# A four-stage transformer kernel on one core: the scan stage's next sequence prepared in half-steps, with more of its elementwise work on GpSimd

## The chip, the cores and the metric

The program runs on one core of one Trainium2 chip. The metric is the time of one execution on the device, in microseconds (us). The engines are named as in the profile: PE (TensorE, matmuls and transposes), DVE (VectorE), ACT (ScalarE), POOL (GpSimd), SP (SyncE, which here only issues DMAs). Each has its own instruction stream, taken in order; they meet at semaphores.

## The reference

Two layers with gates: a selective scan over a context, a mixture of experts, an attention, and a gated network with a Hadamard transform. Only the first is touched:

```python
x = jnp.einsum('ed,bld->bel', in_proj_w, hidden_states)
u = jax.nn.silu(causal_conv(x, conv_w) + conv_b[None, :, None])    # 4 taps
x_dbl = jnp.einsum('ke,bel->bkl', x_proj_w, u)                     # dt_lo, B, C
delta = jax.nn.softplus(dt_proj_w @ dt_lo + dt_proj_b[None, :, None])
# for every t:  state = state * exp(delta * A) + (delta * u) * B;  y = sum_n state * C
y = (y + D[None, :, None] * u) * jax.nn.silu(z)                    # z = layernorm(x)
x = x + jnp.tanh(g_xattn[0]) * swapaxes(y, 1, 2)
```

There are 4 sequences of 512 positions, 512 channels (4 tiles of 128) and 16 state indices n.

## The kernel before

`scan_block` holds the first layer; `moe_block` and `ffn_block` follow, each starting when the one ahead has stored its result. In the scan, channels lie on partitions and positions along the free dimension. The four sequences b run one after the other, each in 16 **steps**, one for a state index n, and a step has two **half-steps** j of two channel tiles. For a half-step:

- POOL multiplies du = delta * u with a row of B, spread over the partitions (`drive_of`, L243), into a ring of four drives;
- ACT makes exp(delta * A) for two tiles (`decay_of`, L353) in one of two PSUM buffers: the decay of half-step k waits until the scan of half-step k - 2 is over;
- DVE runs the recurrence over 2 x 512 positions (`scan_of`, L446), written (n, j) below, and then two adds of the step before (`add_of`, L457): tiles 0 and 1 of step n - 1 behind the scan (n, 0), tiles 2 and 3 behind (n, 1).

PE turns each state to put positions on partitions (`turn_state`, L558; four 128x128 transposes for a position tile), since C is a per-position factor then. Turned tiles go to two PSUM banks that take turns in the order of the turns; `bank_free` makes each turn wait until the tile two places ahead of it was read. State tiles are read by DVE's adds. Two other kinds share the banks: four tiles of the normalised x, which become z (`turn_z`, one behind each of the steps 7 to 10), copied out by ACT (`z_of`, L339), and the four tiles of D * u, the start of the output sum, called **skip** (`turn_skip`), copied out by ACT into `acc` (`init_of`, L333).

While sequence b runs, sequence b + 1 is prepared between its steps: the convolution on PE (`conv_of`, a tap is two matmuls of 512 columns), u = Silu (`u_of`), the x-projection with B and C (`xproj_of`, `cT_of`, `proj_of`), dt (`dt_of`), and the softplus. The softplus is max(v, 0) + log(1 + e) with e = exp(-|v|), and a correction of the rounding in 1 + e: DVE makes (1 + e) - 1 (`lost_of`, L422, "rounding" below), the difference to e (L425), and later the sum of all parts (`delta_of`, L431); POOL adds Relu and Ln (`sum_of`, L229) after step 12, and makes du (`du_of`, L235) after the last drive. At the end of a sequence DVE multiplies `acc` with Silu(z) (L464) and adds the gated product to x (L467), in `x1_of` behind step 0 of the next sequence. SP stores that, and loads x and the rows of B in five pieces (`spread_b`).

The order of everything is written out by hand in the loops of each engine; nothing reorders it. The functions follow with the line numbers of the profile.

Of the kernel before, what the change touches and what calls it, by code (L numbers as in the profile page):

```python
# [40 lines left out]
def scan_block(nc, w, x, ctx_t, x1, b_rows):  # L41
# [4 lines left out]

    UNITS = 2
    RING = 4
    GROUPS = LT * (NS + 2)
    Z_AFTER = 7  # L50
    ROWS = (2, 4, 8, 12, NS)
    with ExitStack() as stack:
# [42 lines left out]
        w_in = sp_y[:, 0:CT, :]  # L95
        tap_rows = sp_l
# [3 lines left out]
        consts = sem("consts")  # L100
        filled = sem("filled")
# [5 lines left out]
        tanh_done = sem("tanh_done")  # L107
        ctx_in = sem("ctx_in")
        x_in = [sem("x_in_even"), sem("x_in_odd")]
# [11 lines left out]
        dt_done = sem("dt_done")  # L121
        relu_done = sem("relu_done")
# [3 lines left out]
        sum_done = sem("sum_done")  # L126
# [13 lines left out]
        x1_out = [sem("x1_out_even"), sem("x1_out_odd")]  # L140
        CONSTS = 8
# [5 lines left out]
        def group(b, n, i):  # L147

            return GROUPS * b + LT * (n + 1) + i + min(max(n - Z_AFTER, 0), LT)

        def z_group(b, j):
            return group(b, Z_AFTER + j, LT - 1) + 1

        def bank_free(eng, g):

            if g < 2:
                return
            b, at = divmod(g - 2, GROUPS)
            for j in range(LT):
                if g - 2 == z_group(b, j):  # L160
                    eng.wait_ge(z_done, LT * b + j + 1)
                    return
            if at < LT:
                eng.wait_ge(init_done, LT * b + at + 1)
                return
            past = sum(z_group(b, j) < g - 2 for j in range(LT))
            eng.wait_ge(add_done, LT * NS * b + at - LT - past + 1)

        @block.sync
        def _(sp):  # L170
# [7 lines left out]
            def load_x(b):  # L178
                if b >= 2:
                    sp.wait_ge(x1_out[b % 2], 16 * (b // 2))  # L180
                sp.dma_start(xs[:, b % 2], x[b].rearrange("(t p) d -> p t d", p=P)).then_inc(x_in[b % 2], 16)
# [13 lines left out]
            load_ctx(0)  # L195
            sp.dma_start(tap_rows[:], w["conv_w"].partition_broadcast(P)).then_inc(consts, 16)
            for dst, src in ((ident[:], "ident"), (w_x[:], "w_x"), (w_dt[:], "w_dt"), (cols[:], "scan_cols"),
                             (a_log[:], "a_log")):
                sp.dma_start(dst, w[src]).then_inc(consts, 16)
# [1819 lines left out]
```

## Time and profile before

| | us |
|---|---|
| median of 3 runs (lowest to highest) | 1593.8 (1592.4 to 1594.9) |
| the profiled execution, its own time | 1593.4 |
| its span, first to last instruction | 1591.6 |
| first scan of sequences 0, 1, 2, 3 | 58.9, 194.2, 337.9, 481.1 |
| last scan of the stage | 601.7 |
| store of the last sequence issued | 614.6 |
| busy over the span: PE, DVE, ACT, POOL | 1259.4, 1011.6, 549.1, 580.8 |
| granted TensorE clock, mean over the span | 0.85 of full speed |

The scan stage is the first 615 us or so. A row of a timeline gives the start, the duration and the engine of an instruction or of several alike (x4), and in brackets how long the engine was idle ahead of it and which instruction ended that. Instructions on one engine overlap a little: the distance from start to start is what one costs in a full stream. A row of waits gives the total, the number of times and the longest.

### The profile page before, as it was taken

The page shows a single profiled execution, that of the slowest core. Times are in us where ns is not written, and L with a number is a line of the kernel's source. Part 1 is how long each engine was busy: PE and PEld are TensorE (multiplying, and loading weights), DVE is VectorE, ACT ScalarE, POOL GpSimd, SP SyncE. Part 2 cuts the span into 40 slices and gives each one's busy share as a digit, 9 for nine tenths or more (in the row PEclk, how much of TensorE's full clock was granted, in tenths as well). Part 3 has the DMA queues.
Part 4 walks back from the last instruction along what each step waited for, and adds up shares of the span by engine and source line. Part 5 has one row for each costly group of instructions (what it writes and reads, how often), then busy time and mean ns, then how long its engine had stood idle before and what let it go on. Part 6 is the DMA issues. An engine that isn't in the chain of part 4 may idle for free. (4 is left out here: it accounts for less than half of the span.)

```text
span 1591.6 us, 18414 instructions
## 1 busy us (share of the span) xinstructions
PE 1259.4 (79%) x6338; PEld 693.8 (44%) x6339; DVE 1011.6 (64%) x1376; ACT 549.1 (35%) x897; POOL 580.8 (36%) x371
## 2 busy tenths in 40 slices
PE   6668667667834562799588956899999999999998
PEld 2335334333533452343466723344434443544443
DVE  3898899799889996865366646654554335333222
ACT  3655545634563451344244423242213011301000
POOL 0673856576565760658578520200200010000000
PEclk8787778688755555898799977899999999999999
DMA  5102011110200004647566553321220012000000
GB/s 186 47 14 81 27 53 37 58 53 27 81 27 27 1 1 147 218 133 151 163 201 186 165 184 102 115 67 53 80 66 1 1 53 67 1 1 27 1 1 27
DMA packets 49144, 116.52 MB, mean 73 GB/s; under 512 B 8126, under 2 KB 9356, under 8 KB 47280
## 3 DMA queue, kind: packets, MB, share of 16 engines
q1 hardware_dynamic: 40064, 88.55, 16.8%
q0 software_dynamic: 9008, 27.02, 6.2%
q8 instruction: 43, 0.70, 0.2%
q14 instruction: 29, 0.24, 0.0%
HBM read 84.16 MB, written 31.40 MB: 73 GB/s over the span
## 5 line engine op out<-in xcount | busy, mean ns | idle before, releaser
L243 POOL TENSOR_TENSOR s_drive<-s_du,s_b_all 128x1024 f32<-128x1024 f32 x128 | 300.9, 2370 | 99.1 <-DVE s_state L446 95.2
L558 PE MATMUL scan_turned<-s_ident,s_state 128*128 128x128 f32 x1024 | 210.5, 364 | 151.7 <-DVE s_acc L457 150.2
L446 DVE TENSOR_TENSOR_SCAN s_state<-scan_decay,s_drive 128x1024 f32<-128x1024 f32 x128 | 291.3, 2276 | 23.0 <-POOL s_drive L243 22.5
L558 PEld LDWEIGHTS scan_turned<-s_ident,s_state 128*128 128x128 f32 x1024 | 163.0, 189 | 226.9 <-DVE s_state L446 194.7
L353 ACT ACTIVATE scan_decay<-s_delta,s_a_neg 128x511 f32<-128x511 f32 x256 | 166.0, 682 | 225.1 <-DVE s_state L446 221.5
L1888 PE MATMUL ffn_g<-f_xt,f_wg 128*128 128x512 f16 x768 | 180.3, 385 | 13.0 <-DVE f_hid L1763 11.6
L457 DVE SCALAR_TENSOR_TENSOR s_acc<-scan_turned,s_c_col,s_acc 128x512 f32<-128x512 f32 x256 | 177.6, 731 | 19.0 <-PE scan_turned L558 18.5
L1763 DVE SCALAR_TENSOR_TENSOR f_hid<-ffn_u,f_sg 128x512 f32<-128x512 f32 x64 | 44.2, 690 | 227.9 <-PE ffn_u L1888 227.9
L1888 PE MATMUL ffn_u<-f_xt,f_wl 128*128 128x512 f16 x768 | 176.7, 380 | 0.0
L1897 PE MATMUL ffn_out<-f_wo,f_h 128*128 128x512 f16 x768 | 175.6, 379 | 1.4 <-DVE f_wo L1693 1.4
L1577 POOL TENSOR_TENSOR f_rstd<-f_var_eps,f_half 128x4 f32<-128x4 f32 x8 | 8.2, 1024 | 396.0 <-DVE f_var_eps L1716 396.0
L1643 ACT ACTIVATE f_sg<-ffn_g 128x512 f32<-128x512 f32 x64 | 38.2, 597 | 321.7 <-PE ffn_g L1888 321.7
L1888 PEld LDWEIGHTS ffn_g<-f_xt,f_wg 128*128 128x128 f16 x768 | 75.1, 99 | 107.2 <-DVE f_hid L1763 11.8
L1897 PEld LDWEIGHTS ffn_out<-f_wo,f_h 128*128 128x128 f16 x768 | 75.1, 98 | 92.6 <-DVE f_wo L1693 2.2
L1888 PEld LDWEIGHTS ffn_u<-f_xt,f_wl 128*128 128x128 f16 x768 | 75.4, 98 | 91.6 <-issue 1.7
L527 PE MATMUL scan_work<-s_ctx_pad,s_w_tap 128*128 128x512 f32 x192 | 103.0, 669 | 2.0 <-ACT s_u L279 2.0
L893 POOL TENSOR_TENSOR m_mix<-m_mix 128x512 f32<-128x512 f32 x64 | 82.0, 1305 | 22.3 <-DMA m_mix<-w_out 21.3
L1327 PE MATMUL moe_out<-m_dn,m_h 128*128 x234 | 87.8, 383 | 1.6 <-DVE m_xs L1192 0.9
L1327 PE MATMUL moe_up<-m_xt,m_up 128*128 128x128 f16 x936 | 87.1, 224 | 0.0
L1327 PEld LDWEIGHTS moe_up<-m_xt,m_up 128*128 x936 | 70.9, 100 | 19.2 <-issue 1.0
L229 POOL TENSOR_TENSOR s_sp_r<-s_sp_r,s_sp_l 128x512 f32<-128x512 f32 x16 | 31.0, 1962 | 88.9 <-ACT s_sp_l L318 88.9
L1280 PE MATMUL moe_out<-m_dn,m_h 128*128 128x512 f16 x192 | 50.4, 419 | 9.6 <-DVE m_h L1130 9.6
(214 smaller groups left out, 1613.9 us busy)
## 6 DMA issues: line engine op xcount, KB each, us to landing
s_b_all<-b_rows_scratch SPq DMA_DIRECT2D x12, 1024.0 KB, 6.3
expert_out_scratch<-m_xs SPq DMA_DIRECT2D x39, 256.0 KB
m_raw_up<-w_up SPq DMA_DIRECT2D x10, 512.0 KB, 6.9
m_raw_dn<-w_down SPq DMA_DIRECT2D x10, 512.0 KB, 7.7
s_xs<-x SPq DMA_DIRECT2D x4, 1024.0 KB, 5.7
s_b_all<-b_rows_scratch SPq DMA_DIRECT2D x8, 512.0 KB, 4.8
x_scratch<-s_xs SPq DMA_DIRECT2D x4, 1024.0 KB, 4.3
m_xs<-x_scratch SPq DMA_DIRECT2D x4, 1024.0 KB, 11.4
```

The source lines that it names most:

```text
L243: nc.gpsimd.tensor_tensor(drive[:, k % RING], du[:, 2 * j:2 * j + 2, :], b_all[:, n, :].unsqueeze(1).broadcast_to([P, 2, L]), ALU.mult).th ...
L353: nc.scalar.activation(decay[k % 2][:, h, 1:], delta[:, b % 2, e, 1:], ACT.Exp, scale=a_neg[:, e, n:n + 1])\
L446: nc.vector.tensor_tensor_scan(dst, by, add, 0.0, ALU.mult, ALU.add).then_inc(scan_done, 1)
L457: nc.vector.scalar_tensor_tensor(acc[:, i, :], turned[group(b, n, i) % 2][:], c_col[:, b % 2, i, 48 + n:49 + n], acc[:, i, :], ALU.mult, A ...
L527: mm = nc.tensor.matmul(work[e % 2][:], w_tap[:, k, c, e * P:(e + 1) * P], ctx_pad[:, c, k:k + L], start=(k == 0 and c == 0), stop=(k == T ...
L558: mm = nc.tensor.transpose(dst[:, e * P:(e + 1) * P], src(e), ident[:])
L893: nc.gpsimd.tensor_tensor(dst[:, :, half_of, :], src[:, :, 0, :], src[:, :, 1, :], op).then_inc(mixed, 1)
L1280: mm = nc.tensor.matmul(bank_out[i][:], h16[:, g % 2, hh, i * P:(i + 1) * P], dn[:, wh, NE * 2 + g % ST, :], start=False, stop=(g % ST == ...
L1327: return nc.tensor.matmul(dst, lhs, rhs, start=start, stop=stop)
L1763: nc.vector.scalar_tensor_tensor(hid[:, side, :], bank_u[:], 1.0 / WS, sg[:, side, :], ALU.mult, ALU.mult).then_inc(hid_done, 1)
L1888: mm = nc.tensor.matmul(dst[:], at(weight[:, wh, :, c, :], t), xt[:, b % 2, xh, c, :], start=(n == 0), stop=(n == 3 * DT - 1))
L1897: mm = nc.tensor.matmul(bank_out[i][:], h16[:, side, hh, i * P:(i + 1) * P], at(wo[:, wh], t), start=(first and n == 0), stop=(last and n ...
```

## The change

- `du` and `acc` get a second buffer, chosen by b % 2; the two weights that were laid over other buffers move into these.
- Of the softplus, DVE keeps the rounding (`rounded_of`, behind step 9). The difference, its sum with Relu, the sum with Ln, and du go to POOL, in portions behind the drives of steps 11 to 15. The order of the sum changes with that.
- The gated product of sequences 0 to 2 goes to POOL, a tile behind the drives of each of the steps 2 to 5 of the next sequence; DVE adds it to x behind step 6. The last sequence keeps the product on DVE.
- ACT's preparation is cut into pieces that stand between half-steps: Ln and Silu(z) in two halves, the Abs and Relu tiles singly. The copies of z move from steps 9 to 12, behind both decays, to steps 10 to 13, between the decays.
- PE turns the skip tiles one by one behind steps 11 to 14 (12 to 15 in sequence 0, whose preparation runs one step later) and ACT copies them three steps on. The x-projection, C and dt move two to three steps ahead.
- The start of sequence 0: ACT copies the input projection first, the x-projection starts tile by tile, dt comes ahead of C, Abs and Exp run tile by tile, Relu and the sums are DVE's, and half of the convolution of sequence 1 moves behind the first skip turns.
- SP stores a sequence during the next one; the rows of B come in three pieces.

ACT, before, sequence 0, steps 10 and 11 (s_sz is z's buffer, scan_decay0 and 1 belong to half 0 and 1; the rows begin with the decays of step 10):

```order
L353 ACTIVATE scan_decay0<-s_delta,s_a_neg 128x511 [waits scan_scan_done]
L353 ACTIVATE scan_decay0<-s_delta,s_a_neg 128x511
L353 ACTIVATE scan_decay1<-s_delta,s_a_neg 128x511 [waits scan_scan_done]
L353 ACTIVATE scan_decay1<-s_delta,s_a_neg 128x511
L339 ACTIVATE s_sz<-scan_turned1 128x512 [waits scan_turned_done]
L353 ACTIVATE scan_decay0<-s_delta,s_a_neg 128x511 [waits scan_scan_done]
L353 ACTIVATE scan_decay0<-s_delta,s_a_neg 128x511
L353 ACTIVATE scan_decay1<-s_delta,s_a_neg 128x511 [waits scan_scan_done]
L353 ACTIVATE scan_decay1<-s_delta,s_a_neg 128x511
L339 ACTIVATE s_sz<-scan_turned0 128x512 [waits scan_turned_done]
```

The same engine in the change, sequence 1, steps 9 to 11, from Abs and Relu of tile 3 on:

```order
L352 ACTIVATE s_sp_y<-scan_work1,s_cols 128x512 [waits scan_dt_done]
L353 ACTIVATE s_sp_r<-scan_work1,s_cols 128x512
L357 ACTIVATE s_sp_y<-s_sp_y 128x2048 [waits scan_abs_done]
L407 ACTIVATE scan_decay0<-s_delta,s_a_neg 128x511 [waits scan_scan_done]
L407 ACTIVATE scan_decay0<-s_delta,s_a_neg 128x511
L392 ACTIVATE s_sz<-scan_turned0 128x512 [waits scan_x1_done,scan_turned_done]
L407 ACTIVATE scan_decay1<-s_delta,s_a_neg 128x511 [waits scan_scan_done]
L407 ACTIVATE scan_decay1<-s_delta,s_a_neg 128x511
L362 ACT_TABLE_LOAD
L362 ACTIVATE s_sp_l<-s_sp_y 128x512 [waits scan_exp_done] x2
L407 ACT_TABLE_LOAD
L407 ACTIVATE scan_decay0<-s_delta,s_a_neg 128x511 [waits scan_scan_done]
```

The copy of z stood behind the decays of both halves of its step; now it stands behind the decay of half 0 of the step after.

PE in the change, sequence 1, steps 8 and 9 (s_xn is the normalised x, whose turn gives z):

```order
L659 MATMUL scan_turned0<-s_ident,s_state 128x128 [waits scan_z_done,scan_scan_done]
L659 MATMUL scan_turned0<-s_ident,s_state 128x128 x3
L659 MATMUL scan_turned1<-s_ident,s_state 128x128 [waits scan_add_done,scan_scan_done]
L659 MATMUL scan_turned1<-s_ident,s_state 128x128 x3
L659 MATMUL scan_turned0<-s_ident,s_state 128x128 [waits scan_add_done,scan_scan_done]
L659 MATMUL scan_turned0<-s_ident,s_state 128x128 x3
L659 MATMUL scan_turned1<-s_ident,s_xn 128x128 [waits scan_add_done,scan_xn_done]
L659 MATMUL scan_turned1<-s_ident,s_xn 128x128 x3
L659 MATMUL scan_turned0<-s_ident,s_state 128x128 [waits scan_add_done,scan_scan_done]
L659 MATMUL scan_turned0<-s_ident,s_state 128x128 x3
L659 MATMUL scan_turned1<-s_ident,s_state 128x128 [waits scan_z_done,scan_scan_done]
L659 MATMUL scan_turned1<-s_ident,s_state 128x128 x3
```

The turn of tile 1 waits for z's copy, as it did before; where the copy stands on ACT is what moved.

The diff, cut to what the prediction speaks of:

```diff
-    ROWS = (2, 4, 8, 12, NS)
+    SKIP_AFTER = 11
+    ROWS = (2, 8, NS)
...
-        du = sb("du", [P, ET, L])
+        du = sb("du", [P, 2, ET, L])
...
-        acc = sb("acc", [P, LT, DI])
+        acc = sb("acc", [P, 2, LT, DI])
...
+        def late(b):
+            return 1 if b == 0 else 0
+        turns = [("skip", 0, 0, i) for i in range(LT)]
+        for b in range(B):
+            for n in range(NS):
+                turns += [("state", b, n, i) for i in range(LT)]
+                if 0 <= n - Z_AFTER < LT:
+                    turns.append(("z", b, 0, n - Z_AFTER))
+                if b + 1 < B and 0 <= n - SKIP_AFTER - late(b) < LT:
+                    turns.append(("skip", b + 1, 0, n - SKIP_AFTER - late(b)))
+        place = {turn: g for g, turn in enumerate(turns)}
...
         def bank_free(eng, g):
...
+            kind, b, n, i = turns[g - 2]
+            if kind == "z":
+                eng.wait_ge(z_done, LT * b + i + 1)
+            elif kind == "skip":
+                eng.wait_ge(init_done, LT * b + i + 1)
+            else:
+                eng.wait_ge(add_done, added(b, n, i))
...
         @block.gpsimd
...
+                    if b and 2 <= n < 2 + LT:
+                        mul_of(b - 1, n - 2)
-                    if n == 3:
+                    if n == 4:
                         rstd_of(b)
-                    if b + 1 < B and n == 12:
-                        sum_of(b + 1)
-                    if b + 1 < B and n == NS - 1:
-                        du_of(b + 1)
+                    if b + 1 < B:
+                        if n == 11 + late(b):
+                            lost_of(b + 1, (0, 1, 2))
+                        if n == 12 + late(b):
+                            lost_of(b + 1, (3,))
+                            rest_of(b + 1, (0, 1))
+                        if n == 13 + late(b):
+                            rest_of(b + 1, (2, 3))
+                            delta_of(b + 1, (0,))
+                        if n == 14 + late(b):
+                            delta_of(b + 1, (1, 2, 3))
+                        if n == NS - 1:
+                            du_of(b + 1, range(ET))
...
         @block.scalar
...
+                    at = n - late(b)
+                    decay_of(b, n, 0)
+                    if b and n == 0:
+                        init_of(b, 2 - late(b - 1))
+                    if b and n == 1:
+                        init_of(b, 3 - late(b - 1))
+                    if b == 1 and n == 2:
+                        init_of(b, 3)
...
+                    if 0 <= n - Z_AFTER - 3 < LT:
+                        z_of(b, n - Z_AFTER - 3)
+                    if b + 1 < B:
+                        if at == 6:
+                            u_of(b + 1, (2, 3))
+                        if at == 8:
+                            proj_of(b + 1)
+                            c_of(b + 1)
+                        if at == 9:
+                            relu_of(b + 1, (1, 2))
+                        if at == 14:
+                            init_of(b + 1, 0)
+                        if at == 15:
+                            init_of(b + 1, 1)
+                    decay_of(b, n, 1)
...
+                    if n == 13:
+                        sz_of(b, 0)
+                    if n == 14:
+                        sz_of(b, 1)
+                    if b + 1 < B:
+                        if at == 1:
+                            u_of(b + 1, (0, 1))
+                        if at == 8:
+                            relu_of(b + 1, (0,))
+                        if at == 9:
+                            relu_of(b + 1, (3,))
+                            exp_of(b + 1)
+                        if at == 10:
+                            ln_of(b + 1, (0, 1))
+                        if at == 11:
+                            ln_of(b + 1, (2, 3))
+                        if at == 12:
+                            skip_of(b + 1)
...
         @block.vector
...
-                    if b and n == 0:
-                        x1_of(b - 1)
                     if n == 2:
                         stats_of(b)
-                    if b + 1 < B:
-                        if n == 12:
-                            lost_of(b + 1)
-                        if n == 14:
-                            delta_of(b + 1)
+                    if b and n == 6:
+                        x1_of(b - 1)
+                    if b + 1 < B and n == 9 + late(b):
+                        rounded_of(b + 1, range(ET))
...
         @block.tensor
...
-                        if n == 7:
+                        if at == 5:
                             xproj_of(b + 1)
-                        if n == 9:
-                            dt_of(b + 1, (0, 1))
-                        if n == 10:
-                            dt_of(b + 1, (2, 3))
+                        if at == 6:
+                            cT_of(b + 1, (2, 3))
+                        if at == 7:
+                            dt_of(b + 1, (2,))
...
                     turn_state(b, n, 2)
                     turn_state(b, n, 3)
-                    if Z_AFTER <= n < Z_AFTER + LT:
+                    if 0 <= n - Z_AFTER < LT:
                         turn_z(b, n - Z_AFTER)
+                    if b + 1 < B and 0 <= at - SKIP_AFTER < LT:
+                        turn_skip(b + 1, at - SKIP_AFTER)
...
-                        if n == 7:
-                            cT_of(b + 1)
+                        if at == 5:
+                            cT_of(b + 1, (0, 1))
+                        if at == 6:
+                            dt_of(b + 1, (0, 1))
+                        if at == 7:
+                            dt_of(b + 1, (3,))
...
-                if b + 1 < B:
-                    turn_skip(b + 1)
```

And the start of sequence 0, on ACT and on PE:

```diff
             u_of(0, range(ET))
             proj_of(0)
-            act.wait_ge(taps_done, TAPS * CT)
-            relu_of(0, range(ET))
-            exp_ln_of(0)
-            skip_of(0)
+            first_exp()
+            ln_of(0, range(ET))
+            c_of(0)
...
                     decay_of(b, n, 1)
+                    if b == 0 and n == 0:
+                        skip_of(0)
+                    if b == 0 and n == 1:
+                        for i in range(LT):
+                            init_of(0, i)
...
             def xproj_of(b):
-                pe.wait_ge(u_done, ET * (b + 1))
                 for e in range(ET):
+                    if e == 0 or b == 0:
+                        pe.wait_ge(u_done, ET * (b + 1) if b else e + 1)
...
             xproj_of(0)
-            cT_of(0)
             pe.wait_ge(x_pad_done, ET)
             dt_of(0, range(ET))
-            for e in (0, 1):
-                for k in range(TAPS):
-                    conv_of(1, e, k)
-            turn_skip(0)
+            cT_of(0, range(LT))
+            for k in range(TAPS):
+                conv_of(1, 0, k)
+            for i in range(LT):
+                turn_skip(0, i)
             for b in range(B):
                 for n in range(NS):
+                    at = n - late(b)
+                    if b == 0 and n == 0:
+                        conv_of(1, 1, 0)
+                        conv_of(1, 1, 1)
                     turn_state(b, n, 0)
                     turn_state(b, n, 1)
```

## Rows read from the trace of the kernel before

**Rows 1.** Waits of DVE, 60 to 600 us: total us, times, longest us
```profile
DVE s_state L446 <- POOL s_drive L243: 22.5, 6, 7.2
DVE s_acc L457 <- PE scan_turned L558: 17.4, 13, 2.7
```

**Rows 2.** Timeline of DVE, a steady stretch: start us, us, engine, line, operation
```profile
84.49 2.28 DVE L446 TENSOR_TENSOR_SCAN s_state<-scan_decay,s_drive 128x1024 f32<-128x1024 f32 x1
86.69 1.38 DVE L457 SCALAR_TENSOR_TENSOR s_acc<-scan_turned,s_c_col,s_acc 128x512 f32<-128x512 f32 x2
87.99 2.28 DVE L446 TENSOR_TENSOR_SCAN s_state<-scan_decay,s_drive 128x1024 f32<-128x1024 f32 x1
```

**Rows 3.** Timeline of DVE, sequence 0 from step 12 on; [idle before <-releaser]
```profile
159.45 1.42 DVE L422 TENSOR_SCALAR s_delta<-s_sp_y 128x512 f32<-128x512 f32 x4
160.79 2.49 DVE L425 TENSOR_TENSOR s_delta<-s_sp_y,s_delta 128x512 f32<-128x512 f32 x4
...
170.50 2.29 DVE L446 TENSOR_TENSOR_SCAN s_state<-scan_decay,s_drive 128x1024 f32<-128x1024 f32 x1 [7.22 <-POOL s_drive L243]
...
184.50 2.49 DVE L431 TENSOR_TENSOR s_delta<-s_sp_r,s_delta 128x512 f32<-128x512 f32 x4
...
201.24 6.61 DVE L464 TENSOR_TENSOR s_sz<-s_acc,s_sz 128x512 f32<-128x512 f32 x4
```

**Rows 4.** POOL: one sum, the source view of all sums, one drive
```profile
160.02 4.38 POOL L229 TENSOR_TENSOR s_sp_r<-s_sp_r,s_sp_l 128x512 f32<-128x512 f32 x1 [14.72 <-ACT s_sp_l L318]
L229 POOL TENSOR_TENSOR s_sp_r<-s_sp_r,s_sp_l x16: 1252/1268/4383, 45.7 to 453.7; 128x512 f32<-128x512 f32 x16
212.78 2.36 POOL L243 TENSOR_TENSOR s_drive<-s_du,s_b_all 128x1024 f32<-128x1024 f32 x1 [6.68 <-DVE s_state L446]
```

**Rows 5.** Timeline of ACT, sequence 0, steps 9 to 14
```profile
135.90 1.30 ACT L353 ACTIVATE scan_decay<-s_delta,s_a_neg 128x511 f32<-128x511 f32 x2 [2.51 <-DVE s_state L446]
137.32 0.60 ACT L339 ACTIVATE s_sz<-scan_turned 128x512 f32<-128x512 f32 x1
...
156.09 1.91 ACT L311 ACTIVATE s_sp_y<-s_sp_y 128x2048 f32<-128x2048 f32 x1
158.02 1.28 ACT L318 ACT_TABLE_LOAD   x1
159.31 2.19 ACT L318 ACTIVATE s_sp_l<-s_sp_y 128x512 f32<-128x512 f32 x4
...
166.64 1.91 ACT L343 ACTIVATE s_sz<-s_sz 128x2048 f32<-128x2048 f32 x1
...
184.55 2.54 ACT L325 ACTIVATE s_sp_y<-s_u,s_cols 128x512 f32<-128x512 f32 x4
```

**Rows 6.** Timelines of PE and DVE: a turn and the add behind it, twice
```profile
131.62 1.04 PE L558 MATMUL scan_turned<-s_ident,s_state 128*128 128x128 f32 x8
132.26 1.41 DVE L457 SCALAR_TENSOR_TENSOR s_acc<-scan_turned,s_c_col,s_acc 128x512 f32<-128x512 f32 x2 [1.92 <-PE scan_turned L558]
...
142.78 1.97 PE L558 MATMUL scan_turned<-s_ident,s_state 128*128 128x128 f32 x8
143.94 1.60 DVE L457 SCALAR_TENSOR_TENSOR s_acc<-scan_turned,s_c_col,s_acc 128x512 f32<-128x512 f32 x2 [1.07 <-PE scan_turned L558]
```

**Rows 7.** Stretches of 7 us: us, busy by engine (x), PEclk, DMA, GB/s
```profile
131.00:138.00 7.00, 4.23 (x32) 3.10 (x30) 5.74 (x6) 3.47 (x6) 3.83 (x2) 0.98 0.86 291
138.00:145.00 7.00, 6.89 (x18) 3.63 (x18) 5.82 (x6) 2.60 (x4) 4.71 (x3) 0.50 0.43 160
```

**Rows 8.** Timeline of all engines, the preparation of sequence 0
```profile
29.95 0.59 ACT L286 ACTIVATE s_proj<-scan_work 64x512 f32<-64x512 f32 x1 [5.97 <-PE scan_work L535]
...
38.97 15.56 PE L527 MATMUL scan_work<-s_ctx_pad,s_w_tap 128*128 128x512 f32 x32
...
58.93 2.28 DVE L446 TENSOR_TENSOR_SCAN s_state<-scan_decay,s_drive 128x1024 f32<-128x1024 f32 x1
...
68.80 1.55 DVE L457 SCALAR_TENSOR_TENSOR s_acc<-scan_turned,s_c_col,s_acc 128x512 f32<-128x512 f32 x2 [2.67 <-PE scan_turned L558]
```

More of the change, by code:

```diff
@@ L249, in _ @@
             pool.wait_ge(filled, 3)
-            sum_of(0)
             for b in range(B):
@@ L294, in norm_of @@
                     act.wait_ge(z_done, LT * b)
-                for i in range(LT):
+                for i in tiles:
                     nc.scalar.activation(xn[:, i, :], xs[:, b % 2, i, :], ACT.Identity, bias=shift[:, i:i + 1],
@@ L299, in relu_of @@
             def relu_of(b, tiles):
-                if b and tiles[0] == 0:
-                    act.wait_ge(turned_done, group(b - 1, -1, LT - 1) + 1)
+                if tiles[0] == 0:
+                    act.wait_ge(turned_done, place["skip", b - 1, 0, LT - 1] + 1)
                     act.wait_ge(delta_done, ET * b)
@@ L326, in skip_of, with init_of, z_of, sz_of @@
                         .then_inc(skip_done, 1)
[L328 to L343 removed]
+            def init_of(b, i):
+                g = place["skip", b, 0, i]
+                act.wait_ge(turned_done, g + 1)
+                if b >= 2:
+                    act.wait_ge(mul_done, LT * (b - 2) + i + 1)
+                nc.scalar.activation(acc[:, b % 2, i, :], turned[g % 2][:], ACT.Copy).then_inc(init_done, 1)
+            def z_of(b, i):
+                g = place["z", b, 0, i]
+                act.wait_ge(turned_done, g + 1)
+                if b and i == 0:
+                    act.wait_ge(x1_done, LT * b)
+                nc.scalar.activation(sz[:, i, :], turned[g % 2][:], ACT.Copy).then_inc(z_done, 1)
+            def sz_of(b, half):
+                act.wait_ge(z_done, LT * b + 2 * half + 2)
+                part = sz[:, 2 * half:2 * half + 2, :]
+                nc.scalar.activation(part, part, ACT.Silu).then_inc(sz_done, 1)
             def decay_of(b, n, j):
@@ L559, in turn, with turn_skip @@
                 mm.then_inc(turned_done, 1)
-            def turn_skip(b):
+            def turn_skip(b, i):
+                g = place["skip", b, 0, i]
                 pe.wait_ge(skip_done, ET * (b + 1))
-                for i in range(LT):
-                    g = group(b, -1, i)
-                    bank_free(pe, g)
-                    turn(turned[g % 2], lambda e: sp_y[:, e, i * P:(i + 1) * P])
+                bank_free(pe, g)
+                turn(turned[g % 2], lambda e: sp_y[:, e, i * P:(i + 1) * P])
             def turn_state(b, n, i):
-                g = group(b, n, i)
+                g = place["state", b, n, i]
                 pe.wait_ge(scan_done, unit(b, n, 1) + 1)
```

277 lines of the change are left out of this document (141 added, 136 removed).

## The prediction

> **What bounds the kernel now.** I read the waits of DVE over the scan first. From 60 to 600 us DVE waits 22.5 us for POOL's drives and 17.4 us for PE's turns [rows 1]; every other gap is under 0.3 us, so DVE's instruction stream sets the stage. Then the timeline of a steady stretch: a scan starts, its two adds start 2.20 us later, the next scan 3.50 us after the first [rows 2]. So a half-step costs 3.50 us and a sequence of 32 half-steps 112 us. Third, what DVE does besides [rows 3]: rounding 1.42, the difference ("lost") 2.49, a gap of 7.22 behind POOL, the final delta 2.49, and the gated product 6.61. The product is the same four-tile work as the difference, and takes 4.1 us more because POOL's drives run. The stages behind the scan start after its last store and should move with it.
>
> **What goes away, for sequences 0 to 2 (three times each).** All of these lie on DVE, the path:
> - difference and delta: 2.49 + 2.49 = 4.98, together 14.9 us;
> - product: 6.61, together 19.8 us (the fourth sequence keeps its product on DVE);
> - the gap of 7.22: POOL's four sums are held up (4.38 us for one against a median of 1.27 [rows 4]) and come in one block before the drives. Now at most 4 short operations stand between two steps. 21.7 us;
> - PE waits: of the 17.4 us, 2.7 belong to the start of sequence 0 [rows 8], 14.7 to the x-projection, the C columns and the dt products. C now comes in halves and dt two steps earlier, away from the z turns; the x-projection stays in the way. I take half, 7 us, of a possible 0 to 14.7.
>
> **The start of sequence 0.** Today the projection is copied at 29.95, the first scan starts at 58.93, the first add at 68.80 [rows 8]. The x-projection now starts tile by tile as u comes, and dt is no longer behind the C columns: about 5 us. The chain behind it becomes: dt and the first Abs 1.2; four times Abs and Exp at about 0.7 each with one table load, 7; one rounding 0.4; differences and rests, eight at 0.62, 5.0; two deltas and two du, 2.5; a drive 2.36 [rows 3 to 5]. That is 18.5 us against 28.4, so the first scan starts near 44. But the skip's turns now wait for work that ACT does after the first decays, and two taps of convolution stand ahead of the first state turn. In the 15.56 us row a pass takes 0.49 us [rows 8]; eight cost 3.9, at half clock about 7. My first add is near 61: a gain of 8, with 5 and 13 as ends.
>
> **What POOL takes on.** A 128x512 operation is 1.27, a drive 2.36 [rows 4]. A sequence has 32 drives, 20 short ones and 1.2 for the row statistics: 102 us, under DVE's 112. The ring of four lets a drive end 14.0 - 2.28 - 2.36 = 9.4 us before its scan. Three insertions cost 3.8 a step where 2 x (3.50 - 2.36) = 2.3 are free, so the lead shrinks 1.5 a step for four steps and 2.8 for the du's: 8.8. It is just covered, and better so if DVE slows. I cost it at nothing; if the cover were gone, the price is in the second rival.
>
> **Ports.** The sum issued at 160.02 ended only when DVE's rounding and difference were through [rows 3, 4], and the product shows the reverse. The rounding now falls 1.3 us into a drive of 2.36, which the same scan released: up to 1.2 us lost, three times. The gated sum x1 moves to step 6, also 1.3 into a drive; no row shows its form in contention, so 0 to 1.2, three times. Sum 3.6 to 7.2; I take 7, because the nearest row, the product, was blocked for whole drives.
>
> **What the change adds: a copy that comes too late.** This is where I expect the gain to go. Two PSUM banks take turns. A z or skip tile occupies one until ACT has copied it; the turn two places on, tile 1 of the next step, needs that bank. Today z of turn step 7 is copied at step 9 behind both decays, the second of which waits for the scan of (8,1). The adds that need the bank follow the scan of (9,0), 3.50 us later: room enough, and DVE shows no wait there. Now the copy stands at step 10 behind the decay of half 0, and that decay may only start when the scan of (9,0) is over. The add of tile 1 is due 0.6 us after that very scan. From its end: decay pair 1.30, copy 0.60 [rows 5], from the start of a turn to the add 0.64 at a granted clock of 0.98 or 1.16 at 0.50 [rows 6, 7]. That is 2.54 or 3.06, less 0.6: DVE stands for 2.0 to 2.5 us. PE is held meanwhile, and all its later turns queue behind; DVE holds its next scan behind the add. z does this 4 x 4 times, the skip tiles, turned three steps ahead of their copy in the same way, 3 x 4 times. 28 x 2.25 = **63 us** (56 to 70), half of them at either clock level (2.4 and 1.2 GHz), as rows 7 show both next to each other.
>
> It grows where ACT comes late to that decay. A half-step leaves 3.50 - 1.30 = 2.2 us beside the decays. Work placed behind the decay of half 1 just before a copy:
> - two Ln with a table load on both sides, 1.28 + 1.10 + 1.28 = 3.7: 1.5 over. Of the two pairs one is covered by DVE's rounding; 3 x 1.5 = 4.5.
> - half the Silu, 1.28 + 0.96 + 1.28 = 3.5: 1.35 over, twice in sequences 1 and 2: 5.4. In sequence 0 the skip's 2.54 comes on top: 3.2. Elsewhere skip and the u tiles add 2.3.
> - tile 3's Abs and Relu and the Exp, 1.2 + 1.91 = 3.1: 0.9 over. But dt of tile 3 now stands on PE behind the z turn, whose bank is freed only after the scan of (8,1): 0 to 2.4 more. I take 2.7, three times: 8.
>
> Together 23 us; 13 without the wait for dt and with the shorter ends, 30 at most [rows 5].
>
> Last, the convolution's taps (2 x 1.9 us a step at full clock) share PE with the held turns in steps 12 to 15 and 0 to 3: 0 to 10, I take 3, since today they fit.
>
> SP stores a sequence one sequence later, ahead of the next rows of B, and B comes in three pieces. The last piece is issued after the previous sequence's last drive and needed at step 8, over 50 us on; x is reloaded 60 us before its use. Nothing.
>
> **The sum.** Away: 14.9 + 19.8 + 21.7 + 7 + 8 = 71.4. Added: 63 + 23 + 7 + 3 = 96. Net +24.6 on the profiled execution's 1593.4, which lies 0.4 under the median of the runs: **1618 us**. With the terms varying separately the forecast's own range is 1598 to 1640.
>
> **Rivals.**
> 1. The copies stay hidden. For it: today there are as many copies into as many banks, and DVE's waits for turns come to 17.4 in all [rows 1]. Against: the new order of ACT. It decides at the price of a copy: with lags and taps halved, below about (71.4 - 7 - 13) / 28 = 1.8 us the kernel becomes faster. With nothing for copies and lags it is 1593.4 - 71.4 + 10 = 1532; in part hidden, up to 1590. Chance 0.18.
> 2. GpSimd becomes the bound instead. If its short operations cost 2.0 as the sums do on average with the one that DVE held up, (4.38 + 3 x 1.27) / 4 [rows 4], insertions cost 6.0 a step: the lead loses 3.7 four times and 5.7 at the du's, 20.5, and 11 us are waited a sequence. Behind waiting copies this is covered; without them it gives 1532 + 33 = 1565. Chance 0.05.
> 3. PE falls to half clock in the held steps, its taps take 3.5 instead of 1.9 and the turns behind them come late too: 24 steps with some 1.0 to 1.3 us more, 1642 to 1650. Chance 0.08.
> 4. Each change of ACT's table costs more than its load. In the row the load starts 0.02 us after the Exp ended, and Ln 0.01 after the load [rows 5]; nothing is left for more. If a switch cost as much again (1.3), nine late insertions with two switches would add 23: 1641. The Trainium skill ("ScalarE: Activation LUTs", What ACT_TABLE_LOAD costs) states 1283 ns for the load plus about 1380 ns of drain; by that figure it would be 25 more, an estimate of 1643. The trace has the first number and no sign of the second. Chance 0.03.
>
> **How the numbers follow.** The forecast has 0.66. What a measurement of this kernel can tell from no change is about 0.2%, 3.2 us. Slower by more: most of the forecast, rivals 3 and 4, 0.72; within: the low end of the forecast and the high end of rival 1, 0.07; faster: rivals 1 and 2, 0.21. A range from 1585 to 1650 leaves out only rivals 1 and 2, for the most part, 0.2.
>
> **What would show it.** In the new profile, DVE's adds should wait some 60 to 90 us for PE's turns, once a step in steps 9 to 15 and 0, while PE waits for ACT's copies; the waits for drives should be near nothing; difference, delta and product should be POOL's at 1.3 us each, and sequences 1 and 2 should take 148 to 152 us from first scan to first scan (by the table above 143.6 and 143.3 today). The first add should be near 61. I am wrong if DVE's waits for turns stay under 40 us: then rival 1 holds. Waits for drives of over 20 us mean rival 2.

## The result and the profile after

| | before | after |
|---|---|---|
| median (lowest to highest), us | 1593.9 (1592.4 to 1594.9), 4 runs | 1623.7 (1623.2 to 1627.1), 4 runs |
| ratio, 95% interval | | 1.0192 [1.0175, 1.0210] |
| the profiled execution, its span | 1593.4, 1591.6 | 1627.1, 1625.3 |
| first scan of sequences 0, 1, 2, 3 | 58.9, 194.2, 337.9, 481.1 | 46.0, 197.4, 353.7, 505.2 |
| last scan of the stage | 601.7 | 633.1 |

The kernel is 1.9% slower; forecast were 1618 us and a range from 1585 to 1650. The profiled execution of after lies 3.4 us over its median, that of before 0.4 under its own, so a sum over the two traces has 33.7 us to explain, not 29.8.

From first scan to first scan a sequence takes 151.4, 156.3 and 151.5 us where it took 135.3, 143.6 and 143.2; the last one, from its first scan to its last, 127.9 for 120.6. The start of sequence 0 is 12.9 us earlier. The page's first lines:

```profile
span 1625.3 us, 18443 instructions
PE 1265.4 (78%) x6338; PEld 701.6 (43%) x6339; DVE 994.4 (61%) x1348; ACT 564.6 (35%) x914; POOL 606.1 (37%) x403
```

DVE does 17 us less than before (994.4 for 1011.6) and POOL 25 more: the move itself took place. The loss must be in waits. The waits of DVE from 44 to 620 us, the answer to [rows 1]:

```profile
DVE s_acc L547 <- PE scan_turned L659: 102.8, 41, 6.0
DVE s_state L535 <- POOL s_drive L278: 2.3, 1, 2.3
```

The wait for POOL's drives has gone (22.5 to 2.3, and these 2.3 are the first drive of all). The wait for PE's turns has grown from 17.4 to 102.8 us. PE in its turn waits less for DVE's adds (106.5 us; 170.0 before, from 60 to 605 us) and, in the same stretch, for two groups of copies on ACT:

```profile
PE scan_turned L659 <- ACT s_sz L392: 66.5, 16, 7.3
PE scan_turned L659 <- ACT s_acc L385: 43.2, 13, 5.1
```

Line 392 is the copy of a z tile (16 of them, 16 waits), line 385 that of a skip tile. In the kernel before no wait of PE ended with a copy of z, and 23.3 us, 7 times, ended with one of skip. How one such copy stops three engines is to be seen in the timeline of after at step 11 of sequence 0 (start, duration, engine, line; in brackets the idle time ahead and what ended it):

```profile
146.26 2.28 DVE L535 TENSOR_TENSOR_SCAN s_state<-scan_decay,s_drive 128x1024 f32<-128x1024 f32 x1
148.46 0.72 DVE L547 SCALAR_TENSOR_TENSOR s_acc<-scan_turned,s_c_col,s_acc 128x512 f32<-128x512 f32 x1
148.57 1.30 ACT L407 ACTIVATE scan_decay<-s_delta,s_a_neg 128x511 f32<-128x511 f32 x2 [3.00 <-DVE s_state L535]
149.81 0.58 ACT L392 ACTIVATE s_sz<-scan_turned 128x512 f32<-128x512 f32 x1
150.53 3.11 PE L659 MATMUL scan_turned<-s_ident,s_state 128*128 128x128 f32 x12 [7.33 <-ACT s_sz L392]
151.65 0.75 DVE L547 SCALAR_TENSOR_TENSOR s_acc<-scan_turned,s_c_col,s_acc 128x512 f32<-128x512 f32 x1 [2.48 <-PE scan_turned L659]
```

The scan ends at 148.5; tile 0 is added at once, tile 1 is not there. ACT has been idle for 3.00 us, because the decay that stands ahead of the copy may start only now; then decays, copy, turn and the add at 151.65. DVE stood for 2.48 us, PE for 7.33. This is the chain that the prediction worked out from [rows 5, 6].

### The profile page after: what moved, and what is told of

It reads as the page before. It is cut to its first block and busy times, and to the rows that moved or that the text cites. A ratio compares the mean times of both kernels' runs of the same rounds, so it can differ in the third digit from the quotient of the medians.

```text
span 1625.3 us, 18443 instructions
## 1 busy us (share of the span) xinstructions
PE 1265.4 (78%) x6338; PEld 701.6 (43%) x6339; DVE 994.4 (61%) x1348; ACT 564.6 (35%) x914; POOL 606.1 (37%) x403
## 5 line engine op out<-in xcount | busy, mean ns | idle before, releaser
L547 DVE SCALAR_TENSOR_TENSOR s_acc<-scan_turned,s_c_col,s_acc 128x512 f32<-128x512 f32 x256 | 180.8, 736 | 105.6 <-PE scan_turned L659 103.8
L1047 POOL DMA_INDIRECT m_xn<-xn_scratch,m_table_u x39 | 38.7, 992 | 37.8 <-DVEq L1290 14.4
```

The costliest lines, as they stand in the source:

```text
L547: nc.vector.scalar_tensor_tensor(acc[:, b % 2, i, :], turned[g % 2][:], c_col[:, b % 2, i, 48 + n:49 + n], acc[:, b % 2, i, :], ALU.mult, ...
```

## Experiments

In each diff the lines of the kernel that is named are the starting point. Ratios are to the kernel before, run beside it on the same chip.

### The copies, one kind at a time

The z copies, in the kernel after the change, go behind the decay of half 1 of the step before:

```diff
-                    if 0 <= n - Z_AFTER - 3 < LT:
-                        z_of(b, n - Z_AFTER - 3)
...
                     decay_of(b, n, 1)
+                    if 0 <= n - Z_AFTER - 2 < LT:
+                        z_of(b, n - Z_AFTER - 2)
```

> The changed kernel, with the four copies of z put back where they stood before: at steps 9 to 12 behind the decays of both halves. Late-copy theory: in the changed kernel's trace DVE waits 54 us for the turns behind the 16 z copies; nearly all of it goes, some 4 us of it (turns behind dt) stays: 1574 us, 1565 to 1585. Rival, GpSimd sets the pace and the waits for turns only cover it: waits for drives come up in their place, 1600 or more. Rival, PE is late by its own load (taps, dt, half clock): 1615 to 1625.

Measured: 1576.0 us, 0.9886 [0.9867, 0.9905].

The skip copies alone, two steps behind their turn and behind the decay of half 1:

```diff
-                    if b and n == 0:
-                        init_of(b, 2 - late(b - 1))
...
-                        if at == 14:
-                            init_of(b + 1, 0)
...
                     decay_of(b, n, 1)
+                    if b and 0 <= n + NS - SKIP_AFTER - 2 - late(b - 1) < LT:
+                        init_of(b, n + NS - SKIP_AFTER - 2 - late(b - 1))
+                    if b + 1 < B and 0 <= at - SKIP_AFTER - 2 < LT:
+                        init_of(b + 1, at - SKIP_AFTER - 2)
```

> The changed kernel, with the copies of the skip tiles moved from the third step after their turn, between the decays, to the second, behind both decays; z stays late. Late-copy theory: the 36 us that DVE waits behind the 12 skip copies go: 1588 us, 1580 to 1598. Rival GpSimd: waits for drives come up at steps 13 to 15 and 0, 1605 or more. Rival PE: 1615 to 1625.

Measured: 1582.8 us, 0.9945 [0.9924, 0.9967].

Both edits together:

> The changed kernel with both kinds of copies behind both decays, z at steps 9 to 12, skip two steps after the turn. Late-copy theory: both gains add up, 1537 us, 1528 to 1552, under the kernel before by the 71 us that the change was costed to take away less ports and taps. Rival GpSimd: its 20 short operations a sequence are no longer covered, DVE waits 30 us or more for drives, 1565 or more. Rival PE: over 1600.

Measured: 1535.7 us, 0.9645 [0.9629, 0.9661]. The waits of DVE for turns, 44 to 620 us, first with z moved, then with skip moved, then with both:

```profile
DVE s_acc L547 <- PE scan_turned L659: 60.7, 29, 6.7
```
```profile
DVE s_acc L541 <- PE scan_turned L653: 66.8, 27, 7.0
```
```profile
DVE s_acc L541 <- PE scan_turned L653: 17.0, 11, 6.3
```

From 102.8 the z copies take 42.1 away, the skip copies 36.0, both 85.8. The times say the same: against the kernel before, 1.92% slower becomes 1.14% faster, 0.55% faster and 3.55% faster; in microseconds of 1593 the steps are 48.8, 39.3 and 87.1, and the first two add up to the third. So the cause is shown by undoing it, each half for itself: 16 z copies cost 3.05 us each, 12 skip copies 3.3. No operation was moved back to DVE for that. Without late copies the change is worth 3.55%, 56.6 us; 61 stood in the prediction for that case (1593.4 - 1532).

The reverse, in the kernel before: its z copies, and nothing else, go half a step later, between the two decays.

```diff
                     for j in range(UNITS):
                         decay_of(b, n, j)
+                        if j == 0 and 0 <= n - Z_AFTER - 3 < LT:
+                            z_of(b, n - Z_AFTER - 3)
...
-                    if Z_AFTER + 2 <= n < Z_AFTER + 2 + LT:
-                        z_of(b, n - Z_AFTER - 2)
```

> The kernel before, with one thing of the change: each copy of z moved one half-step on, to the next step between its decays. Late-copy theory: 16 waits of 2.0 to 2.5 us, three of them (the last z tile of sequences 0 to 2) longer, since Exp and Ln stand ahead of that copy, but partly in place of the 7.2 us gap behind GpSimd: 1593.9 + 36 to 50, some 1635 us, 1622 to 1650. Either rival: no change, 1590 to 1600, since neither GpSimd nor PE has other work.

Measured: 1645.1 us, 1.0332 [1.0315, 1.0349], 52 us more. So the copy's place is enough by itself, without second buffers or work on GpSimd. The last sequence gives the price undisturbed, since nothing is prepared beside it: from its first scan to its last 130.8 us for 120.6, four copies at 2.6. In the others more comes on top: a copy behind the Ln costs 7.26 there, and the four roundings of a sequence, which took 1.42 [rows 3], now meet POOL's work. In return nearly all of the 22.5 us that DVE waited for drives [rows 1] goes:

```profile
DVE s_acc L457 <- PE scan_turned L558: 72.5, 30, 7.3
DVE s_state L446 <- POOL s_drive L243: 0.8, 3, 0.3
...
172.61 0.75 DVE L457 SCALAR_TENSOR_TENSOR s_acc<-scan_turned,s_c_col,s_acc 128x512 f32<-128x512 f32 x1 [7.26 <-PE scan_turned L558]
...
176.77 5.28 DVE L422 TENSOR_SCALAR s_delta<-s_sp_y 128x512 f32<-128x512 f32 x4
```

### The wait for dt

In the kernel after the change, PE takes the last dt product of a sequence ahead of the z turn instead of behind it:

```diff
                     turn_state(b, n, 3)
+                    if b + 1 < B and at == 7:
+                        dt_of(b + 1, (3,))
                     if 0 <= n - Z_AFTER < LT:
                         turn_z(b, n - Z_AFTER)
...
-                        if at == 7:
-                            dt_of(b + 1, (3,))
```

> The changed kernel, with the last dt product ahead of the z turn on PE instead of behind it. If tile 3's Abs, Relu and Exp come late because dt waits behind that turn, the wait for the first z copy (4.2 to 4.7 us) falls to 2.5 to 3.4, and the 1.3 us ahead of it goes in two sequences: 3 to 10 us off, 1617 us. If the Exp alone makes it: 1622 to 1626.

Measured: 1624.3 us, 1.0210 [1.0189, 1.0231]: no difference to the 1.0192 of after. A miss. The place itself did change. After, at step 10 of sequence 0:

```profile
132.53 0.75 DVE L547 SCALAR_TENSOR_TENSOR s_acc<-scan_turned,s_c_col,s_acc 128x512 f32<-128x512 f32 x1 [1.27 <-PE scan_turned L659]
132.63 1.91 ACT L357 ACTIVATE s_sp_y<-s_sp_y 128x2048 f32<-128x2048 f32 x1
134.44 1.30 ACT L407 ACTIVATE scan_decay<-s_delta,s_a_neg 128x511 f32<-128x511 f32 x2
135.66 0.59 ACT L392 ACTIVATE s_sz<-scan_turned 128x512 f32<-128x512 f32 x1
...
137.52 0.75 DVE L547 SCALAR_TENSOR_TENSOR s_acc<-scan_turned,s_c_col,s_acc 128x512 f32<-128x512 f32 x1 [4.24 <-PE scan_turned L659]
```

and with dt first:

```profile
132.67 0.75 DVE L547 SCALAR_TENSOR_TENSOR s_acc<-scan_turned,s_c_col,s_acc 128x512 f32<-128x512 f32 x1 [0.95 <-PE scan_turned L659]
...
136.81 0.75 DVE L547 SCALAR_TENSOR_TENSOR s_acc<-scan_turned,s_c_col,s_acc 128x512 f32<-128x512 f32 x1 [3.39 <-PE scan_turned L659]
```

5.51 us of waiting became 4.34, so dt's place was worth 1.2 here and in sequence 1, 0.4 in sequence 2: 2.7 in all and not the 7 expected. The rest of that wait belongs to the Exp ahead of the decay and of the copy, and stays. The 2.7 do not show in the total either: the waits for turns add up to 103.3 us for 102.8. They are lost at places that the edit does not touch, the first add of all (7.00 for 6.04), say. Stretches of 5 us ahead of that add and at the x-projection, after and then with dt first (length, busy time of PE, weight load, DVE, ACT, POOL, then the granted clock):

```profile
54.00:59.00 5.00, 5.00 (x18) 2.75 (x17) 0.06 (x1) 2.10 (x4) 5.00 (x3) 0.87 0.00 0
105.00:110.00 5.00, 5.00 (x22) 2.41 (x21) 3.41 (x4) 1.61 (x3) 3.77 (x2) 0.85 0.00 0
```
```profile
54.00:59.00 5.00, 5.00 (x13) 2.23 (x12) 0.00 (x0) 1.64 (x3) 5.00 (x3) 0.75 0.00 0
105.00:110.00 5.00, 5.00 (x15) 1.91 (x14) 2.91 (x3) 1.83 (x3) 3.85 (x2) 0.73 0.00 0
```

The clock was back at its upper level (2.4 GHz) later in the second kernel, and the taps and turns of these stretches took longer. Whether that is this edit's doing or varies from one execution to the next, one trace of each cannot tell; it stays open.

### The rounding and GpSimd

The four roundings took 4.65 us in the kernel after, three times, against 1.42 before [rows 3]. First try, to get them out of the way: directly behind the scan of half-step 1, ahead of the adds.

```diff
                         scan_of(b, n, j)
+                        if j == 1 and b + 1 < B and n == 9 + late(b):
+                            rounded_of(b + 1, range(ET))
                         if last:
                             add_of(*last, (2 * j, 2 * j + 1))
...
-                    if b + 1 < B and n == 9 + late(b):
-                        rounded_of(b + 1, range(ET))
```

> The changed kernel, with the rounding put directly behind the scan of the second half-step, ahead of the two adds, so that it reaches the port before the drive that this scan releases. Port theory: the four roundings take 1.4 us instead of 4.65, three times: 1614 us, 1611 to 1618. If the 4.65 come from anything else than the order in which the two engines reach the port: 1622 to 1627.

Measured: 1626.6 us, 1.0232 [1.0199, 1.0265]: nothing gained. A miss, and the trace says why. After, then with the rounding first:

```profile
140.55 2.36 POOL L278 TENSOR_TENSOR s_drive<-s_du,s_b_all 128x1024 f32<-128x1024 f32 x1 [6.86 <-DVE s_state L535]
141.69 4.65 DVE L500 TENSOR_SCALAR s_delta<-s_sp_y 128x512 f32<-128x512 f32 x4
143.27 4.18 POOL L246 TENSOR_TENSOR s_delta<-s_sp_y,s_delta 128x512 f32<-128x512 f32 x3 [0.36 <-DVE s_delta L500]
```
```profile
139.76 5.69 DVE L500 TENSOR_SCALAR s_delta<-s_sp_y 128x512 f32<-128x512 f32 x4
139.92 2.44 POOL L278 TENSOR_TENSOR s_drive<-s_du,s_b_all 128x1024 f32<-128x1024 f32 x1 [6.85 <-DVE s_state L535]
142.32 4.25 POOL L246 TENSOR_TENSOR s_delta<-s_sp_y,s_delta 128x512 f32<-128x512 f32 x3
```

The scan that lets the rounding start lets a drive start 0.16 us later. I had moved the rounding into the drive, not out of it, and it took 5.69 us instead of 4.65. The single durations, minimum, median and maximum of the four (the source view of the rounding's line, after and then with the rounding first), show how the two engines share:

```profile
L500 DVE TENSOR_SCALAR s_delta<-s_sp_y x4: 414/1482/1507, 141.7 to 144.9; 128x512 f32<-128x512 f32 x4
```
```profile
L500 DVE TENSOR_SCALAR s_delta<-s_sp_y x4: 400/1482/2565, 139.8 to 144.0; 128x512 f32<-128x512 f32 x4
```

One rounding alone is 0.40. One that finds a drive running takes 2.57, the drive's own 2.36 to 2.44 and a little; the others, beside POOL's differences, take 1.48 each, and a difference takes 1.44 instead of 1.27: here they go by turns, one instruction of DVE, one of POOL. The Trainium skill ("SBUF — State Buffer", Who interferes with whom) calls the pair of ports that VectorE and GpSimd share an exclusive lock: beside a VectorE instruction in a two-port mode, which `tensor_scalar`, the rounding's kind, can enter, the one that issues first holds the pair for its whole instruction and the other is blocked. By that rule the rounding would be held, not slowed, and these four durations agree with it; which mode the rounding ran in, no row tells. Nor is going by turns the only outcome: in the kernel before, a sum that POOL issued 0.57 us into the same four roundings ended only after these and the four differences behind them, 4.38 us later, and the roundings kept their 1.42 [rows 3, 4]. What decides between the two outcomes, no run here shows.

The same edits in one kernel, both copies early, rounding first, x1 likewise directly behind its scan, dt first:

> Both copies early, rounding and x1 directly behind their scan, the last dt product ahead of the z turn. Late-copy, port and dt theories together: 1537 less 9, 6 and 1: 1521 us, 1512 to 1540. Rival GpSimd: 1560 or more.

Measured: 1542.7 us, 0.9693 [0.9667, 0.9720], slower than both copies alone (0.9645) and over the 1512 to 1540 expected: a miss. The rounding takes 5.68 there too (4.66 with both copies alone), and an add of x1 1.13 us on average where it took 0.85, since one in each of three sequences now takes 2.84 (the lines of DVE, both copies early and then this kernel):

```profile
L547 DVE SCALAR_TENSOR_TENSOR s_xs<-s_sz,s_tanh_g,s_xs 128x512 f32<-128x512 f32 x16 | 12.6, 848 | 0.0
```
```profile
L547 DVE SCALAR_TENSOR_TENSOR s_xs<-s_sz,s_tanh_g,s_xs 128x512 f32<-128x512 f32 x16 | 17.2, 1132 | 0.0
```

Three times 1.0 and sixteen times 0.28 are 7.6 us, about what the kernel lost (1542.7 for 1535.7).

With this reading two more kernels. Starting from both copies early, POOL's first difference waits for all four roundings, so that they no longer go by turns:

```diff
-                    pool.wait_ge(soft, ET * b + e + 1)
+                    pool.wait_ge(soft, ET * (b + 1))
```

> The kernel with both copies placed earlier (1535.7 us), and GpSimd's three differences now wait until all four roundings are done, where the first difference started behind the first rounding. In the trace of that kernel the four roundings take 4.67 us from the first start to the last end, with the differences taking turns between them; one alone is about 0.40. Port theory (a rounding and a GpSimd operation exclude each other): 0.40, then 1.25 behind the end of the drive, then twice 0.35 to 0.40, so 2.4 and 2.25 less, three times: 6.8 us, 1529 (1526 to 1532). Rival: the roundings are slow for another reason, or the gain is taken back by later differences: 1536 (1533 to 1539).

Measured: 1528.1 us, 0.9595 [0.9577, 0.9613], against 0.9645 without the edit: 0.5%, 8 us of 1590. Its roundings, on the timeline and in the source view:

```profile
133.48 2.52 DVE L494 TENSOR_SCALAR s_delta<-s_sp_y 128x512 f32<-128x512 f32 x4
136.08 3.72 POOL L246 TENSOR_TENSOR s_delta<-s_sp_y,s_delta 128x512 f32<-128x512 f32 x3 [1.37 <-DVE s_delta L494]
```
```profile
L494 DVE TENSOR_SCALAR s_delta<-s_sp_y x4: 411/412/1511, 133.5 to 135.6; 128x512 f32<-128x512 f32 x4
```

Three roundings have their 0.41 again; one still waits out the drive. In the last one, which starts from this kernel, no GpSimd operation stands beside the rounding at all: it comes directly behind the scan, and the drive that this scan releases waits for it.

```diff
                 if k >= RING:
                     pool.wait_ge(scan_done, k - RING + 1)
+                if j == 1 and b + 1 < B and n == 11 + late(b):
+                    pool.wait_ge(soft, ET * (b + 2))
...
                         scan_of(b, n, j)
+                        if j == 1 and b + 1 < B and n == 9 + late(b):
+                            rounded_of(b + 1, range(ET))
...
-                    if b + 1 < B and n == 9 + late(b):
-                        rounded_of(b + 1, range(ET))
```

> The same, and the roundings now stand directly behind the scan of half-step 1, and the drive of two steps later waits until they are done, so that no GpSimd operation runs beside them. Port theory: four roundings in 1.42 us as in the kernel before, 3.25 less than 4.67, three times: 9.8 us, 1526 (1523 to 1529). Rival of the two misses: it is not the port, but the adds and turns that come later when the rounding stands ahead of them; then no gain over the same change without the move: 1529 to 1536, with waits for turns or drives of 1 to 2 us more at the step of the rounding.

Measured: 1527.6 us, 0.9610 [0.9584, 0.9636]. In the trace:

```profile
134.62 1.41 DVE L496 TENSOR_SCALAR s_delta<-s_sp_y 128x512 f32<-128x512 f32 x4
...
135.94 1.40 DVE L543 SCALAR_TENSOR_TENSOR s_acc<-scan_turned,s_c_col,s_acc 128x512 f32<-128x512 f32 x2
136.16 2.36 POOL L280 TENSOR_TENSOR s_drive<-s_du,s_b_all 128x1024 f32<-128x1024 f32 x1 [4.09 <-DVE s_delta L496]
```

The roundings take 1.41 us, what they took in the kernel before: so it was the neighbour on GpSimd and nothing in the instruction. But the time, though within the 1523 to 1529 expected, is no better than with the simple wait, and not for the rival's reason: behind the rounding no wait over 0.15 us stands in its step. The waits for turns do rise, from 14.0 us (difference behind all four roundings) to 19.7, at the x-projection and the dt products, work that the edit does not touch. Three of these waits, of 1.27 us, do stand in the step of the rounding, but in its first half-step, ahead of the rounding and behind a dt product; with the simple wait only sequence 0 has one. There the two profiled executions differ in the clock. Stretches at the dt products of sequence 0, the simple wait first:

```profile
116.00:121.00 5.00, 5.00 (x17) 2.92 (x16) 3.92 (x4) 4.34 (x8) 3.82 (x2) 0.72 1.01 345
```
```profile
116.00:121.00 5.00, 4.95 (x9) 2.10 (x10) 2.76 (x2) 2.93 (x5) 3.85 (x2) 0.50 0.78 321
```

Two dt products took 2.05 us in the first and 3.78 in the second, and DVE waited 0.98 and 3.17 for the turn behind them. The 3.3 us that the rounding gives back (three times 2.52 - 1.41) are of the size of these waits. The rival of the expectation falls by the trace; whether the clock fell earlier because of the edit stays open.

The fastest kernels of the study are these two, 4.0 and 3.9% under before, 5.9 and 5.7% under after, with no difference between them that the intervals show.

## Why the prediction was right, and where its terms were off

**The mechanism.** It was the one predicted. Of the marks that the prediction set, waits for drives near nothing (2.3 us) and the first add near 61 (58.9) were met, sequence 2 took 151.5 of the 148 to 152, and POOL's short operations took 1.27 to 1.38 on average (1.3 stood there); two came out higher than set, the waits for turns (102.8 where 60 to 90 stood; under 40 would have meant rival 1) and sequence 1 with 156.3. Rival 1 (the copies stay hidden) and rival 2 (GpSimd becomes the bound) gave 1532 to 1590 and 1565; with the copies moved ahead the kernel ran at 1535.7, so GpSimd is no bound at that speed, and rival 1's floor of 1532 was close to what the change is worth without late copies. Of rival 3 the condition came true, the price did not: the turns behind all 16 z copies ran at a granted clock of 0.50, but apart from the first add DVE waited behind a tap only four times, 0.30 to 0.70 us, and not 24 times for 1.0 to 1.3.

**Copies: 63 us, 2.0 to 2.5 each.** Copies with nothing late ahead of them made DVE wait 1.79 to 1.85 us at full clock and 2.47 to 2.48 at half, so the working held. Half of either level was assumed; in the trace the turns behind 22 of the 28 copies ran at the lower level, 4 at the upper and 2 in between. By the prices above that makes some 66 us for 63. A skip copy at the upper level and a z copy at the lower, after, then the stretches around them (granted clock 1.00 and 0.50, ahead of the last two numbers):

```profile
202.32 0.75 DVE L547 SCALAR_TENSOR_TENSOR s_acc<-scan_turned,s_c_col,s_acc 128x512 f32<-128x512 f32 x1 [1.79 <-PE scan_turned L659]
...
582.73 0.75 DVE L547 SCALAR_TENSOR_TENSOR s_acc<-scan_turned,s_c_col,s_acc 128x512 f32<-128x512 f32 x1 [2.47 <-PE scan_turned L659]
```
```profile
200.00:204.00 4.00, 2.35 (x10) 1.37 (x11) 2.21 (x3) 1.51 (x3) 2.16 (x1) 1.00 0.00 0
580.00:584.00 4.00, 2.31 (x10) 1.98 (x11) 1.53 (x3) 1.46 (x3) 2.04 (x1) 0.50 0.00 0
```

**Lags of ACT: 23 us.** Over the 28 copies the waits come to about 89 us (51 for z, 38 for skip), 3.2 each; forecast were 63 + 23 = 86. Behind two Ln the wait was 4.05 in place of 2.48, 1.6 more (1.5 forecast); behind half the Silu 3.96, 1.5 more (1.35); behind tile 3's Abs and Relu and the Exp, with the wait for dt, 5.51, 5.51 and 4.70, so 3.0, 3.0 and 2.2 more (2.7).

**Ports: 7 us.** Mis-sized, and for the wrong neighbour. I priced the rounding against the drive, 1.2 a sequence; that part is right (the first rounding took 1.51 us where one alone takes 0.41). I did not see that the rounding's own first result releases POOL's first difference, and that the two then go by turns: 4.65 - 1.42 = 3.2 a sequence, 9.7 in all. x1 lost 1.4 in all, on two of its twelve adds (1.07 and 1.77 us for 0.74). Together 11 for 7.

**PE waits: 7 gained.** Of the 102.8 us of waits for turns 89 belong to copies and 6.0 to the first add; 8 are left where 14.7 were: 7 gained, as forecast. Of the 14.7, though, 1.7 were not the x-projection's, C's or dt's: three waits of 0.43 to 0.70 us, at step 2, stood behind a tap. The largest of the 8, 3.17, stands at step 9 of sequence 0, behind two dt products at half clock.

**Start: 8 gained.** The first add came at 58.94 for 68.80, 10 gained (5 to 13 given).

**GpSimd at nothing, with 28 late copies as its cover.** It held without them too: in the kernel with both copies early the only wait for a drive is the first, 2.3 us.

**Taps: 3.** Hardly anything came. Apart from the first add, four of the waits for turns stand behind a tap, each in the half-step after a late skip copy, 2.0 us in all (they are in the 38 above), where the taps of the kernel before cost 1.7; so "today they fit" was not quite so either. With both copies early no add but the very first waits behind a tap. One of the four, after:

```profile
182.05 3.35 PE L626 MATMUL scan_work<-s_ctx_pad,s_w_tap 128*128 128x512 f32 x4
...
185.88 1.41 DVE L547 SCALAR_TENSOR_TENSOR s_acc<-scan_turned,s_c_col,s_acc 128x512 f32<-128x512 f32 x2 [0.64 <-PE scan_turned L659]
```

**Table switches (rival 4).** After shows them where they count, behind the decays and ahead of the late copy:

```profile
155.95 1.28 ACT L362 ACT_TABLE_LOAD   x1
157.25 1.15 ACT L362 ACTIVATE s_sp_l<-s_sp_y 128x512 f32<-128x512 f32 x2
158.41 1.28 ACT L407 ACT_TABLE_LOAD   x1
159.71 1.30 ACT L407 ACTIVATE scan_decay<-s_delta,s_a_neg 128x511 f32<-128x511 f32 x2
...
162.79 0.75 DVE L547 SCALAR_TENSOR_TENSOR s_acc<-scan_turned,s_c_col,s_acc 128x512 f32<-128x512 f32 x1 [4.05 <-PE scan_turned L659]
```

From the start of a load to the next instruction 1.30 us, twice, and the wait behind it 1.6 longer than a plain one: a switch is its load. Rival 4 falls.

**The sum again, with what was measured,** against 33.7 us between the two profiled executions: forecast 24.6, copies and lags +3, ports +4, start -2, the taps -3 as they lie within the waits already counted, the stages behind the scan +2 (992.2 us from the last scan to the end, for 989.9). DVE's adds, costed at nothing, took 180.8 us in all for 177.6, 3 more. That is 32; some 2 are not assigned. So the direction and the mechanism were right, copies and lags together within 3 us, and the one term of weight that was clearly mis-sized is the rounding beside GpSimd.

## What to carry to other kernels

When a PSUM tile is turned into one of two banks, ask what stands ahead of the instruction that empties it, and price that instruction by its whole queue: a copy moved half a step, to behind a decay that waits for the scan, cost 3 us each time, 28 times, and ate all that the rest of the change had gained. When work goes to GpSimd, look which DVE instructions will now meet it, and above all whether DVE's first result releases GpSimd in the midst of the same series; a single wait for the last result was worth 8 us (6.4 of them in the roundings themselves). And undo one placement at a time before giving up a change: here two moved copies and one wait turn +1.9% into -4.0%.

## What I had not expected of the hardware

Four roundings of 0.41 us and three differences of POOL at 1.27 us, released by the first of them, took turns one by one, so that DVE's series took 4.65 us in place of 1.42, though in the kernel before the same four went through without a break while a sum of POOL was held for 4.38; beside a drive a rounding waits it out, 2.57 us where it meets nearly the whole of it. The scan, of twice the size, took 2.28 us all the while, though drives ran beside it. And the clock of one and the same stretch differed between the traces of two kernels (0.72 and 0.50 at the dt products), which moved waits of 1 to 3 us about; with one profile of each kernel, waits of that size are no evidence for an edit.
